# Causal attention on one core: quarters of the weighted values at other places among the turned score banks, second normalisation at another place in VectorE's list

## The chip, the cores and the metric

The kernel runs on one core of one Trainium2 chip. The metric is the time of the whole program on the device in microseconds (us), the median of several runs. A profiled execution gives the trace from which the rows come: TensorE (PE, with its weight loads PEld), VectorE (DVE), ScalarE (ACT), GpSimd (POOL) and SyncE (SP) each work through their own list of instructions in order and meet at semaphores.

## What is computed

The program is a chain of four blocks on 16 sequences of 256 positions and 128 channels: causal attention, a routed feed-forward, a gated scan and six layers of local attention, each with a residual and a normalisation. Only the first block is changed:

```
qkv = x @ W_qkv + b_qkv              # 16 heads of 8 channels
att = softmax(where(causal, q k^T / sqrt(8), -inf))
y = att @ v
x = layernorm(x + y @ W_proj + b_proj)
```

## The kernel before

`causal_attention` (lines 47 to 544) takes the 16 sequences through a pipeline of slots. In slot k the sequence k is projected and its row maxima are found, the sequence p = k - 1 has its scores computed again in turned form and its exponentials taken, t = k - 2 has its weighted values, normalisation and output projection, and u = k - 3 has the end of its layer norm. Each engine's list for one slot is written out in a function `slot`; slots 0 to 3 stand alone, slots 4 to 15 run in a loop of two, and three further slots (16 to 18) drain the pipeline. Steps of sequences that don't exist are left out, so slots 2 to 15 are the 14 that hold both a new sequence k and a sequence t.

TensorE's slot has two halves. The first: projection jobs 0 and 1 of sequence k, the turned maxima, the variance matmul, job 2, and then a loop over the 12 turned score banks of p (`scores_turned`, lines 181 and 185 with the mask `a_mask_k`; `SCORE_JOBS` says which heads each holds). Among these banks stand projection jobs 3 to 7 (`QK_AFTER`: behind banks 1, 3, 5, 7 and 9; line 163) and the eight quarters of the weighted values of t (`V_AFTER`; `attend`, line 242). Quarters 0, 1 and 4, 5 multiply the exponentials with V into bank 6, quarters 2, 3 and 6, 7 sum them into bank 7; quarters 4 to 7 write the same two banks again, so quarter 4 waits until the first normalisation has read them (`y_ready`). The half ends with the V projection (`values`, line 173). In the second half TensorE makes the 12 score banks of k (`scores`, mask `a_mask_q`) in four PSUM banks that are used in turn: bank 4 waits for the first row maximum, and so on. The output projection of t (`output`, line 264) stands behind bank 6 and waits for both normalisations; the mean matmul (line 271) stands behind bank 9.

ScalarE (`exponentials`, line 339) takes the exponential of each turned bank, and among those, at the places of `QK_AFTER`, the steps that split q and k in bf16 pieces: `second_piece` (line 328) of job n - 2 and `first_piece` (line 315) of job n. GpSimd sums `third_piece` (line 383). VectorE's rests (`rest_of`, line 424, two instructions for each of eight jobs) come between: the rest of a job needs its first piece, and GpSimd's sum of the job two before. The order of VectorE is: rests 0 to 2 with the maxima taken off q, the layer norm of u, rests 3 and 4, the first normalisation (`normalised(t, 0)`: a reciprocal of 128x512 at line 479 and a multiplication into `a_Y` at line 481), rests 5 to 7, the V copy (`values`, line 433), and the 12 row maxima (line 450), among which stand the second normalisation, the residual (line 500) and the centring (line 508). It ends with five small instructions that cut the maxima in pieces (lines 459 to 467). The attention stage issues no DMA in its slots; SyncE clears rows in DRAM beside its start.

Of the kernel before, what the change touches and what calls it, by code (L numbers as in the profile page):

```python
# [46 lines left out]
def causal_attention(nc, dram, X, rows_dram):  # L47
# [8 lines left out]
    with ExitStack() as ctx:  # L56
# [46 lines left out]
        def wait(eng, name, seq, per=1, part=None):  # L103

            if isinstance(seq, int) and not 0 <= seq < SEQS:
                return
            eng.wait_ge(s[name], seq * per + (per if part is None else part))
# [5 lines left out]
        def live(seq):  # L113
            return not isinstance(seq, int) or 0 <= seq < SEQS
# [12 lines left out]

        SCORE_JOBS = [(i, j) for j in (1, 2, 0) for i in range(4)]
        QK_AFTER = {1: 3, 3: 4, 5: 5, 7: 6, 9: 7}
        V_AFTER = {0: (0,), 2: (1,), 4: (2, 3), 8: (4,), 10: (5, 6), 11: (7,)}  # L130

        @block.sync
        def _(sp):
# [13 lines left out]
        def _(pe):  # L147
# [3 lines left out]
            def project(k, par, job):  # L151

                if not live(k):
                    return
                if job == 0:
                    wait(pe, "xf_ready", k)
                    wait(pe, "v_ready", k - 1)
                if job == 1:
                    wait(pe, "rest_ready", k - 1, 16)
                if job >= 2:  # L160
                    wait(pe, "rest_ready", k, 16, 2 * job - 2)
                for g in range(2):
                    mm = nc.tensor.matmul(banks[4 + job % 2][:, 256 * g:256 * g + 256],
                                          Wqk[:, job // 4, 2 * (job % 4) + g, :], xf[:, par, :], start=True, stop=True)
                mm.then_inc(s["qk_done"], 1)
# [58 lines left out]
            def attend(t, par, quarter):  # L224

                if not live(t):
                    return
                gp, what, g = quarter // 4, quarter // 2 % 2, quarter % 2
                if quarter == 0:
                    wait(pe, "pt_ready", t, jobs)  # L230
                    wait(pe, "std_ready", t - 1)
                    wait(pe, "v_ready", t)
                if quarter == 2:
                    wait(pe, "xc_ready", t - 1)
                if quarter == 4:
                    wait(pe, "y_ready", t, 2, 1)
                bank, at, G = banks[6 + what], 256 * g, 2 * gp + g
                for tile in range(2):
                    for i in range(4):
                        w = ones[:] if what else V[:, par, tile, 4 * G + i, :]  # L240
                        rhs = PTa[:, par, i, G, :] if tile == 0 else PTb[:, par, i, G, :]
                        mm = nc.tensor.matmul(bank[32 * i:32 * i + 32, at + 128 * tile:at + 256], w, rhs,
                                              start=tile == 0, stop=tile == 1, skip_group_check=True)
                mm.then_inc(s["pv_done"], 1)
# [34 lines left out]
            def slot(k, par):  # L279
# [6 lines left out]
                for job in range(jobs):  # L286
                    scores_turned(p, was, job)
                    if job in QK_AFTER:
                        project(k, par, QK_AFTER[job])
                    for quarter in V_AFTER.get(job, ()):  # L290
                        attend(t, par, quarter)
# [114 lines left out]
        def _(dve):  # L406
# [5 lines left out]
            def rest_of(k, job):  # L412

                if not live(k):
                    return
                wait(dve, "first_ready", k, 16, 2 * job + 2)
                if job >= 2:
                    wait(dve, "split_ready", k, 8, job - 1)
                else:
                    wait(dve, "split_ready", k - 1, 8, job + 7)  # L420
                for g in range(2):
                    G = 2 * (job % 4) + g
                    cols = slice(256 * g, 256 * g + 256)
                    nc.vector.scalar_tensor_tensor(rest[:, job % 2, cols], banks[4 + job % 2][:, cols],
                                                   qk_bias[:, job // 4, G:G + 1], first[:, job % 2, cols], ALU.add, ALU.add)\
                        .then_inc(s["rest_ready"], 1)

            def values(k, par):
                if not live(k):
                    return  # L430
                wait(dve, "v_done", k)
                wait(dve, "pv_done", k - 2, 8)
                nc.vector.tensor_tensor(V[:, par, :, :, 0:A_DH], banks[4][:, 0:256].rearrange("p (t h d) -> p t h d", t=2, d=A_DH),
                                        v_bias[:].rearrange("p (h d) -> p h d", d=A_DH).unsqueeze(1).to_broadcast([128, 2, A_HEADS, A_DH]),
                                        ALU.add).then_inc(s["v_ready"], 1)

            def row_maxima(k, job):
                if not live(k):
                    return
                i, j = SCORE_JOBS[job]  # L440
                wait(dve, "s_done", k, jobs, job + 1)
                if job == 0:
                    wait(dve, "piece_ready", k - 1, 5)
                heads = mx[:].rearrange("p t (g i) -> p t g i", i=4)
                if j == 0:
                    dst, src = heads[:, 0, :, i], banks[job % 4][:].rearrange("p (g t) -> p g t", g=4)
                else:
                    dst = heads[:, 1, 2 * (j - 1):2 * j, i]
                    src = banks[job % 4][:].rearrange("p (g t) -> p g t", g=2)
                nc.vector.tensor_reduce(dst, src, AX_X, ALU.max).then_inc(s["max_ready"], 1)  # L450
# [18 lines left out]
            def normalised(p, gp):  # L469

                if not live(p):
                    return
                wait(dve, "pv_done", p, 8, 4 * gp + 4)
                if gp == 1:
                    wait(dve, "y_ready", p, 2, 1)
                else:
                    wait(dve, "y_ready", p - 1, 2)
                    wait(dve, "out_done", p - 1)
                nc.vector.reciprocal(rsum[:], banks[7][:]).then_inc(s["rsum_ready"], 1)
                wait(dve, "rsum_ready", p, 2, gp + 1)  # L480
                nc.vector.tensor_tensor(Y[:, 2 * gp:2 * gp + 2, :].rearrange("p g t -> p (g t)"), banks[6][:], rsum[:], ALU.mult)\
                    .then_inc(s["y_ready"], 1)

            def take_maxima_off(p, was, half):

                if not live(p):
                    return
                wait(dve, "s_done", p, jobs)
                for t in range(2):
                    wait(dve, "mt_done", p, 4, 2 * half + t + 1)  # L490
                    part = qs[:, was, 4 * half:4 * half + 4, 128 * t:128 * t + 128]
                    nc.vector.tensor_tensor(part, part, banks[2 * half + t][:].rearrange("p (g t) -> p g t", g=4), ALU.add)\
                        .then_inc(s["q_aug"], 1)
# [16 lines left out]
            def layernorm(t):  # L510
                if not live(t):
                    return
                wait(dve, "std_ready", t)
                nc.vector.reciprocal(rstd[:], std[:]).then_inc(s["rstd_ready"], 1)
                wait(dve, "rstd_ready", t)
                nc.vector.tensor_tensor(X[:, t, PAD:], xc[:], rstd[:], ALU.mult).then_inc(s["x_ready"], 1)
                wait(dve, "x_ready", t)

            def slot(k, par):
                p, t, u = k - 1, k - 2, k - 3  # L520
                rest_of(k, 0)
                take_maxima_off(p, 1 - par, 0)
                rest_of(k, 1)
                take_maxima_off(p, 1 - par, 1)
                rest_of(k, 2)
                layernorm(u)
                rest_of(k, 3)
                rest_of(k, 4)
                normalised(t, 0)
                rest_of(k, 5)  # L530
                rest_of(k, 6)
                rest_of(k, 7)
                values(k, par)
                for job in range(jobs):
                    row_maxima(k, job)
                    if job == 2:
                        normalised(t, 1)
                    if job == 8:
                        residual(t)
                    if job == 11:  # L540
                        centred(t)
                pieces_of_maxima(k)

            run(dve, slot)


# [2214 lines left out]
```

## Time and profile before

| | |
|---|---|
| median of 3 runs | 4941.85 us (4931.88 to 4949.79) |
| profiled execution, device time | 4947.01 us |
| its span, first to last instruction | 4945.2 us |
| TensorE busy in the span | 86% |
| VectorE busy in the span | 79% |
| attention stage | about 0 to 713 us of the span |

The busy shares are means over stages with different limits, and a matmul counts as busy for as long as the trace models it, also at half rate. What a change in one stage is worth is read from the waits and the order of that stage. In a timeline a row is a run of like instructions (x8 is eight of them), and the number in brackets is the idle time of the engine ahead of it and what ended it; a run's duration is from the start of its first to the end of its last, so on TensorE, where instructions overlap, the distance between two starts is the better measure of a step.

### The profile page before, as it was taken

To read this page: it belongs to the slowest core of one execution; us is meant where nothing else is said; L and a number is where in the kernel's file an instruction comes from. 1 tells how busy PE (TensorE), PEld (TensorE's weight loads), DVE (VectorE), ACT (ScalarE), POOL (GpSimd) and SP (SyncE) were. 2 spreads that over 40 slices of the span, in tenths; PEclk is the share of its full clock that TensorE was granted. 3 is DMA by queue.
4 is the path that set the end of the run, shared out by engine and by line. 5 is a ranking of instruction groups with operands and counts; after the bars stand their busy time and mean duration, and the time that the engine had idled before them with its cause. 6 is when DMAs were issued, how large, how long until landed. Compare 5 with 4: busy or idle time off the path is not lost. (4 is left out here: it accounts for less than half of the span.)

```text
span 4945.2 us, 190997 instructions
## 1 busy us (share of the span) xinstructions
PE 4260.3 (86%) x74084; PEld 3406.5 (69%) x74097; DVE 3918.9 (79%) x6558; ACT 3412.9 (69%) x5995; POOL 2760.6 (56%) x3213
## 2 busy tenths in 40 slices
PE   7999965797545899989998899989998899989996
PEld 4444432574323788877887788878887788878884
DVE  5777756644357899978998799978998799978996
ACT  5555521353324789878997799878997799878994
POOL 3222213542223677666776677666776677666771
PEclk9998977898767999999999999999999999999997
DMA  3000004352201211121112111121111111111110
GB/s 146 1 0 0 0 0 131 105 200 74 83 28 39 55 42 46 42 65 42 47 44 58 43 46 47 42 65 42 43 44 55 48 47 47 50 52 43 46 47 29
DMA packets 142030, 257.58 MB, mean 52 GB/s; under 512 B 34160, under 2 KB 56944, under 8 KB 137072
## 3 DMA queue, kind: packets, MB, share of 16 engines
q1 hardware_dynamic: 133520, 235.49, 16.2%
q0 software_dynamic: 8192, 17.84, 1.2%
q8 instruction: 201, 3.29, 0.3%
q14 instruction: 117, 0.96, 0.1%
HBM read 70.76 MB, written 44.04 MB: 23 GB/s over the span
## 5 line engine op out<-in xcount | busy, mean ns | idle before, releaser
L2465 POOL TENSOR_TENSOR d_rc<-d_rc,d_rs 128x512 f32<-128x512 f32 x768 | 964.6, 1278 | 556.2 <-DVE d_rs L2548 539.5
L2475 POOL TENSOR_TENSOR d_rc<-d_rc,d_inv 128x1024 f32<-128x1024 f32 x384 | 723.4, 1905 | 162.9 <-DVE d_inv L2569 162.5
L2031 PE MATMUL d_pair<-d_W_high,d_xs_high 128*128 128x512 f32 x1152 | 529.7, 460 | 111.9 <-DVE d_W_low L2534 41.1
L2548 DVE TENSOR_TENSOR d_rc<-d_pair,d_rot 128x512 f32<-128x512 f32 x768 | 527.9, 687 | 109.3 <-ACT d_sq L2280 89.3
L2280 ACT ACTIVATE d_sq<-d_pair 128x512 f32<-128x512 f32 x768 | 436.5, 597 | 142.9 <-PE d_pair L2031 127.4
L2548 DVE TENSOR_TENSOR d_rs<-d_pair,d_rot 128x512 f32<-128x512 f32 x768 | 522.5, 680 | 0.0
L2031 PE MATMUL d_pair<-d_W_high,d_xs_low 128*128 128x512 f32 x1152 | 468.9, 407 | 0.0
L2031 PE MATMUL d_pair<-d_W_low,d_xs_high 128*128 128x512 f32 x1152 | 468.6, 407 | 0.0
L2558 DVE TENSOR_REDUCE d_ss<-d_sq 128x16 f32<-128x1024 f32 x384 | 448.2, 1208 | 0.3 <-ACT d_sq L2280 0.3
L2178 PE MATMUL d_pair<-d_OT,d_Wo 128*128 128x128 f32 x3072 | 380.5, 278 | 0.0
L2075 PE MATMUL d_pair<-d_ident,d_rc 128*128 128x128 f32 x3072 | 367.9, 273 | 1.0 <-ACT d_sq L2280 1.0
L2178 PEld LDWEIGHTS d_pair<-d_OT,d_Wo 128*128 128x128 f32 x3072 | 364.2, 195 | 0.1
L2031 PEld LDWEIGHTS d_pair<-d_W_high,d_xs_high 128*128 128x128 f32 x1152 | 223.5, 194 | 203.3 <-issue 114.8
L2150 PEld LDWEIGHTS d_pair<-d_VW,d_PT 64*32 64x32 f32 x18432 | 260.3, 107 | 147.2 <-issue 147.2
L2150 PE MATMUL d_pair<-d_VW,d_PT 64*32 64x64 f32 x18432 | 301.5, 230 | 65.2 <-issue 65.0
L2576 DVE TENSOR_REDUCE d_mx<-d_pair 128x16 f32<-128x1024 f32 x192 | 234.6, 1222 | 145.9 <-PE d_pair L2117 145.5
L2075 PEld LDWEIGHTS d_pair<-d_ident,d_rc 128*128 128x128 f32 x3072 | 343.2, 142 | 2.1 <-issue 1.7
L2117 PEld LDWEIGHTS d_pair<-d_KT,d_QT 64*32 64x32 f32 x24576 | 256.9, 105 | 119.6 <-issue 119.3
L2117 PE MATMUL d_pair<-d_KT,d_QT 64*32 64x64 f32 x24576 | 292.6, 226 | 43.3 <-issue 43.3
L2329 ACT ACTIVATE d_V<-d_pair 128x512 f32<-128x512 f32 x384 | 228.1, 594 | 146.5 <-PE d_pair L2150 110.7
L2150 PE MATMUL d_pair<-d_V,d_PT 64*32 64x64 f32 x6144 | 301.2, 231 | 6.4 <-issue 6.4
L2296 ACT ACTIVATE d_QT<-d_pair 128x1024 f32<-128x1024 f32 x192 | 196.9, 1025 | 154.2 <-PE d_pair L2075 154.2
(370 smaller groups left out, 11175.0 us busy)
## 6 DMA issues: line engine op xcount, KB each, us to landing
d_VW<-d_V SPq DMA_DIRECT2D x768, 128.0 KB
d_VW<-d_V SPq DMA_DIRECT2D x576, 64.0 KB
leaf_rows<-a_zeros SPq DMA_DIRECT2D x12, 1152.0 KB, 14.8
q_xrow<-leaf_rows SPq DMA_DIRECT2D x24, 576.0 KB
leaf_out<-q_yrow SPq DMA_DIRECT2D x24, 512.0 KB
d_W_whole<-Wqkv_dram SPq DMA_DIRECT2D x7, 1536.0 KB, 7.0
f_xrow<-leaf_rows SPq DMA_DIRECT2D x8, 576.0 KB, 3.7
b_table<-q_w_dram SPq DMA_DIRECT2D x4, 1024.0 KB, 8.6
```

Source lines behind the costliest of these rows:

```text
L2031: mm = nc.tensor.matmul(target, x_part[:, t.par, :], w_part[:, c, :], start=n == 0, stop=n == 2)
L2075: mm = nc.tensor.transpose(ps[:, hp // 4, (hp % 4) * 128:(hp % 4) * 128 + 128], source(hp), ident[:])
L2117: mm = nc.tensor.matmul(s_pair[WIN * w:WIN * w + WIN, odd, hp * DH:hp * DH + DH], QT[rows, hp, WIN * w:WIN * w + WIN], KT[rows, hp, at + W ...
L2150: mm = nc.tensor.matmul(o_pair[WIN * w:WIN * w + WIN, odd, hp * DH:hp * DH + DH], PT[rows, hp, WIN * w:WIN * w + WIN], window_values(t, w, ...
L2178: mm = nc.tensor.matmul(proj_bank[:, 0:128], Wo[:, hp, :], OT[:, hp, :], start=hp == 0, stop=hp == HP - 1)
L2280: nc.scalar.activation(sq[:, half, 512 * j:512 * j + 512], ps[:, j, :], ACT.Square).then_inc(s[f"s{qk}{j}_ready"], 1)
L2329: nc.scalar.activation(V[:, t.par, j, :], v_pair[:, j, :], ACT.Copy).then_inc(s[f"v{j}_ready"], 1)
L2465: nc.gpsimd.tensor_tensor(own[:, :, a, :], own[:, :, a, :], other[:, :, 1 - a, :], ALU.add).then_inc(s[f"add{qk}_ready"], 1)
L2475: nc.gpsimd.tensor_tensor(heads(rc[:, t.par, half, :]), heads(rc[:, t.par, half, :]), inv[:, t.par, half, :].unsqueeze(2).to_broadcast([12 ...
L2548: ins = nc.vector.tensor_tensor(heads(target), heads(ps[:, j, :]), rot[:, t.par, half, cs, :].unsqueeze(1).to_broadcast([128, HP, DH]), AL ...
L2558: nc.vector.tensor_reduce(ss[:, half, :], heads(sq[:, half, :]), AX_X, ALU.add).then_inc(s[f"ss{qk}_ready"], 1)
L2576: nc.vector.tensor_reduce(mx[:], s_pair[:].rearrange("p a (h n) -> p (a h) n", n=DH), AX_X, ALU.max)\
```

## The change

`V_AFTER` places quarter 1 behind bank 1 instead of 2, quarters 2 and 3 behind bank 3 instead of 4, quarter 4 behind bank 6 instead of 8, quarter 5 behind bank 7 and quarter 6 behind bank 8 (both stood behind 10), and quarter 7 behind bank 9 instead of 11. A projection job that stands behind the same bank goes ahead of the quarters. In VectorE's list the second normalisation of t goes from behind the third row maximum to ahead of the V copy. No instruction is added or left out, and the semaphores that each step waits for stay the same.

```
-        V_AFTER = {0: (0,), 2: (1,), 4: (2, 3), 8: (4,), 10: (5, 6), 11: (7,)}
+        V_AFTER = {0: (0,), 1: (1,), 3: (2, 3), 6: (4,), 7: (5,), 8: (6,), 9: (7,)}
@@ causal_attention, VectorE's slot
                 rest_of(k, 7)
+                normalised(t, 1)
                 values(k, par)
                 for job in range(jobs):
                     row_maxima(k, job)
-                    if job == 2:
-                        normalised(t, 1)
                     if job == 8:
                         residual(t)
```

## Rows read from the trace of the kernel before

**Rows 1.** Busy time by stretch: length, PE, PEld, DVE, ACT, POOL, PEclk, DMA, GB/s.

```profile
30.00:650.00 620.00, 558.33 (x4146) 299.03 (x4147) 449.92 (x711) 326.40 (x593) 159.05 (x154) 0.90 0.03 14
```

**Rows 2.** Waits of PE, 30 to 700 us: total us, times, longest.

```profile
PE a_bank L264 <- DVE a_Y L481: 39.2, 16, 4.2
PE a_bank L242 <- DVE a_Y L481: 15.2, 15, 4.3
```

**Rows 3.** Timeline of DVE, the V copies (start, us, engine, line, operation, wait).

```profile
97.56 0.42 DVE L433 TENSOR_TENSOR a_V<-a_bank,a_v_bias 128x256 f32<-128x256 f32 x1 [1.69 <-PE a_bank L173]
...
300.19 0.42 DVE L433 TENSOR_TENSOR a_V<-a_bank,a_v_bias 128x256 f32<-128x256 f32 x1 [1.76 <-PE a_bank L173]
343.49 0.42 DVE L433 TENSOR_TENSOR a_V<-a_bank,a_v_bias 128x256 f32<-128x256 f32 x1 [1.85 <-PE a_bank L173]
382.54 0.42 DVE L433 TENSOR_TENSOR a_V<-a_bank,a_v_bias 128x256 f32<-128x256 f32 x1 [1.76 <-PE a_bank L173]
...
628.55 0.42 DVE L433 TENSOR_TENSOR a_V<-a_bank,a_v_bias 128x256 f32<-128x256 f32 x1 [1.76 <-PE a_bank L173]
```

**Rows 4.** Busy time by stretch, columns as above, behind two output waits.

```profile
306.50:319.50 13.00, 12.66 (x39) 7.21 (x40) 8.06 (x17) 0.45 (x1) 0.61 (x1) 0.50 0.00 0
350.50:353.50 3.00, 3.00 (x8) 1.84 (x6) 1.80 (x4) 0.00 (x0) 0.00 (x0) 0.50 0.00 0
```

**Rows 5.** Timeline of PE, first half of a slot, 373 to 383 us.

```profile
373.13 0.39 PE L181 MATMUL a_bank<-a_mask_k,a_ident_b 128*128 128x512 bf16 x1
...
373.77 1.13 PE L163 MATMUL a_bank<-a_xf,a_Wqk 128*128 128x256 f32 x4
...
374.74 0.38 PE L181 MATMUL a_bank<-a_mask_k,a_ident_b 128*128 128x512 bf16 x1
...
375.88 0.64 PE L242 MATMUL a_bank<-a_PTa,a_V 128*32 128x256 f32 x8 [0.43 <-DVE a_Y L481]
...
376.67 0.39 PE L181 MATMUL a_bank<-a_mask_k,a_ident_b 128*128 128x512 bf16 x1
...
381.79 0.71 PE L173 MATMUL a_bank<-a_Wv,a_xf 128*128 128x128 f32 x4
...
382.34 0.38 PE L181 MATMUL a_bank<-a_mask_q,a_ident_b 128*128 128x512 bf16 x1
```

**Rows 6.** Timeline of DVE and ACT, the same slot, 370 to 380 us.

```profile
370.96 0.87 DVE L424 SCALAR_TENSOR_TENSOR a_rest<-a_bank,a_qk_bias,a_first 128x256 f32<-128x256 f32 x2 [1.41 <-POOL a_qs L383]
...
371.64 0.60 ACT L339 ACTIVATE a_PTa<-a_bank 128x512 f32<-128x512 f32 x1 [0.56 <-PE a_bank L185]
371.75 3.35 DVE L479 RECIPROCAL a_rsum<-a_bank 128x512 f32<-128x512 f32 x1
...
373.64 1.09 ACT L339 ACTIVATE a_PTa<-a_bank 128x512 f32<-128x512 f32 x2
...
375.13 0.69 DVE L481 TENSOR_TENSOR a_Y<-a_bank,a_rsum 128x512 f32<-128x512 f32 x1
...
375.74 1.75 DVE L424 SCALAR_TENSOR_TENSOR a_rest<-a_bank,a_qk_bias,a_first 128x256 f32<-128x256 f32 x4
...
379.90 0.88 DVE L424 SCALAR_TENSOR_TENSOR a_rest<-a_bank,a_qk_bias,a_first 128x256 f32<-128x256 f32 x2 [2.41 <-POOL a_ks L383]
```

**Rows 7.** Timeline of all engines, second half of a slot, 349 to 361 us.

```profile
349.82 2.48 DVE L450 TENSOR_REDUCE a_mx<-a_bank 128x2 f32<-128x512 f32 x4
349.96 3.38 PE L264 MATMUL a_bank<-a_Y,a_Wp 128*128 128x256 f32 x8 [2.20 <-DVE a_Y L481]
353.13 0.63 PE L181 MATMUL a_bank<-a_mask_q,a_ident_b 128*128 128x512 bf16 x1
...
360.22 0.24 DVE L467 CAST a_M<-a_mx_rest 128x32 bf16<-128x32 f32 x1
```

**Rows 8.** Timeline of PE in the first drain slot, 660 to 662 us.

```profile
660.04 0.64 PE L242 MATMUL a_bank<-a_PTa,a_V 128*32 128x256 f32 x8 [1.68 <-DVE a_Y L481]
...
661.76 0.61 PE L181 MATMUL a_bank<-a_mask_k,a_ident_b 128*128 128x512 bf16 x1
```

More of the change, by code:

```diff
@@ L129, in causal_attention @@
         QK_AFTER = {1: 3, 3: 4, 5: 5, 7: 6, 9: 7}
-        V_AFTER = {0: (0,), 2: (1,), 4: (2, 3), 8: (4,), 10: (5, 6), 11: (7,)}
+        V_AFTER = {0: (0,), 1: (1,), 3: (2, 3), 6: (4,), 7: (5,), 8: (6,), 9: (7,)}
         @block.sync
@@ L532, in slot @@
                 rest_of(k, 7)
+                normalised(t, 1)
                 values(k, par)
@@ L535, in slot @@
                     row_maxima(k, job)
-                    if job == 2:
-                        normalised(t, 1)
                     if job == 8:
```

## The prediction

> **What bounds the kernel now.** I read the stretches first. The attention stage fills 620 us of the 4945.2 us span, and in it TensorE is busy for 558.33 us, VectorE for 449.92 us, at a mean granted clock of 0.90 [rows 1]; the 4232 us behind the stage share no instruction with the change. No engine is full, so the stage is a chain that changes hands, and the list of waits says where: TensorE waits 39.2 us in 16 pieces for `a_Y` ahead of the output projection (line 264) and 15.2 us in 15 pieces ahead of a quarter of the weighted values (line 242) [rows 2]. Of the 16, 14 are in slots that also bring in a new sequence, 2.20 us each; the other two lie in the drain.
>
> Then the length of a slot, from one V copy to the next. From the first full slot (97.56) to the last (628.55) there are 14 copies, 13 periods, 530.99 us, so 40.85 us on average; a short slot is 382.54 - 343.49 = 39.05 us and a long one 343.49 - 300.19 = 43.30 us [rows 3]. The work is the same in both. The clock makes the difference: after each of the 14 output waits it falls to the lower level (1.2 of 2.4 GHz), for about 3 us in the short slot and for about 13 us in the long one; the two rows show a granted clock of 0.50 over 350.5 to 353.5 and over 306.5 to 319.5, and the other 12 look the same with lengths between [rows 4]. So a wait of TensorE is paid for twice here, as idle time and as half-rate work behind it.
>
> Last the order within a slot. Its first half (turned scores, exponentials, splitting q and k) ends with the V copy; its second half (scores, row maxima) ends with the cast that closes the pieces of the maxima. In the slot that I use, the first half begins at 360.46, when that cast (360.22 plus 0.24) ends [rows 7].
>
> **Quarters 1 to 3, each one score bank sooner.** TensorE issues the same work up to the end of score bank 5; banks 2, 3 and 4 come later by one quarter or by two. ScalarE hides it: the next exponentials wait their turn behind its splitting work, and only the one at 371.64 waited for a bank, bank 5, which is not moved [rows 6]. If the cover of bank 4 fails, a fraction of the 0.56 us of that wait is lost. I take nothing. The gain side is nothing as well: the first normalisation needs quarters 0 to 3, but VectorE reaches it only behind the rest of job 4 (it starts at 370.96 and the reciprocal follows at 371.75), and that rest waited for GpSimd, not for TensorE [rows 6].
>
> **Quarter 4, from behind bank 8 to behind bank 6.** This is the costly edit. Quarter 4 overwrites the banks that the first normalisation reads, so it waits until `a_Y` is written: the multiplication starts at 375.13 and the next instruction of VectorE at 375.74 [rows 6]. TensorE finishes bank 6 at 373.13, when bank 7 begins [rows 5]. Today it fills the time with bank 7 (0.64), projection job 6 (0.97) and bank 8 (0.64), then idles briefly and starts quarter 4 at 375.88 [rows 5]. After the change it stands from 373.13 to 375.88, 2.75 us, and the three steps, 2.25 us, come behind quarter 4. Queued behind the wait is the whole rest of TensorE's list, and for that wait exponential 7 in ScalarE's fixed order (it ran in the pair at 373.64), behind it splitting job 4, first piece 6, and so on through GpSimd's and VectorE's chain [rows 6].
>
> **Quarters 5 to 7, ahead of banks 8 to 11.** From the start of quarter 4 the list becomes: quarter 4 (0.79, from 375.88 to 376.67), bank 7, job 6, quarter 5, bank 8, quarter 6, bank 9, then projection job 7. That is 0.79 + 0.64 + 0.97 + 0.79 + 0.64 + 0.79 + 0.64 = 5.26 us, so job 7 starts at 381.14; today it starts one bank after 376.67, at 377.31 [rows 5]. The last rest of VectorE follows job 7 by 2.59 us today (379.90 less 377.31), which makes 383.73 after the change [rows 6]. The shift, 3.83 us, is larger than the 2.25 us because quarters 5 and 6 now lie ahead of job 7 as well.
>
> **Second normalisation ahead of the maxima.** It removes the wait of 2.20 us ahead of the output projection [rows 7], and moves 3.99 us of VectorE (reciprocal start 371.75 to next instruction 375.74 [rows 6]) to before the V copy. Quarter 7 is done by 382.9 (job 7 at 381.14, plus 0.97 and 0.79), so the normalisation runs at once: the rest of job 7 (0.88) ends at 384.6, the normalisation at 388.6, the V copy (0.42 [rows 3]) at 389.1, and the first maximum (0.62, a quarter of 2.48 [rows 7]) at about 389.75. Banks 0 to 3 are full by then and TensorE stands again, because bank 0 is read only then: behind quarter 7 lie banks 10 and 11 (1.28) and V (0.55, from 381.79 to 382.34 [rows 5]), to 384.7; four banks at 0.64 end at 387.3, and bank 4 can start only at 389.75. So the output wait is not removed; 2.45 us of idle time appear a few banks sooner. From there, at the full clock, three banks (1.94), the output projection (eight matmuls, two projection jobs' worth, 1.94) and bank 7 (0.64) end at 394.3. The rest of the half I take from the row: bank 7 was full at about 354.06 (it began at 353.13 at a mixed clock) and the half closed at 360.46, 6.40 us later [rows 7]. So the half ends at 400.7, and the slot takes 400.7 - 360.46 = 40.2 us, with no fall of the clock at all.
>
> **The clock.** The trace shows no slot with two such waits, so I bound it. Least: no fall, 40.2 us, a gain of 0.65 us on the mean of 40.85. A fall of the short kind costs 1.5 us: the output projection ran from 349.96 to 353.13, 3.17 instead of 1.94, and the mask matmul behind it another 0.24 (0.63 instead of 0.39 [rows 5, 7]). An average fall costs 1.8 us more (40.85 less 39.05), a long one 4.25 more (43.30 less 39.05) [rows 3]. Both new waits, 2.75 and 2.45 us, are longer than the 2.20 us that brought a fall 14 times in 14 [rows 4, 7]; and the drain slot shows quarter 4 itself waiting only 1.68 us, with a mask matmul of 0.61 us instead of 0.39 behind it, half rate [rows 5, 8]. I therefore count two falls: two short ones make 43.2, two average ones 46.8. I take one average and one short, less 0.3 us that falls into the waits themselves: 40.2 + 3.3 + 1.5 - 0.3 = 44.7 us, 3.85 us over the mean. TensorE is on the path in both places, so half-rate work there isn't hidden.
>
> The Trainium skill, in "TensorE: Matmul & The Clock Gate", section "Loop structure matters more than you think", says that copying a result out of PSUM by VectorE does not cool TensorE, and that long DMA waits do. By it neither new wait would cost clock, and the slot would stay at 40.2 us. The 14 waits on `a_Y` in this trace speak against it [rows 2, 4].
>
> **The sum.** 14 slots x 3.85 us = 54 us. In the drain slot the first normalisation comes one bank (0.64 us) sooner, since it waits for quarter 3 there: minus 1 us. Together 53 us. The profiled execution took 4947.01 us, 4945.2 of them span, 0.1% over the median of 4941.85, so I add to the median: 4995 us.
>
> **The rivals.** (1) The forecast: quarter 4 stands for the first normalisation and the clock falls. For it: VectorE's fixed order, and the row where quarter 4 already waits today even with 2.25 us of work ahead of it [rows 2, 5]. Chance 0.75, 4975 (two short falls) to 5025 (two average ones). (2) The waits are there but the clock stays up, or falls for one short stretch in a slot: 40.2 to 41.7 us, 14 x (-0.65 to 0.85), so 4933 to 4954, no change that can be told. Against it stand 14 falls in 14. Chance 0.16. The Trainium skill's sentence on "Loop structure matters more than you think" in "TensorE: Matmul & The Clock Gate" would give the 4933. (3) Faster: the first normalisation follows quarter 3 closely, so that the wait of 2.75 us at quarter 4 is not there. It needs `a_Y` by 373.13, that is a reciprocal before 369.1, and decides when the rest of job 4 is ready that soon. Then the slot is 40.2 - 2.75 = 37.5 us without a fall, 39.0 with one short one behind the second wait: 14 x (-3.4 to -1.85), 4894 to 4916. Against it: that rest waits for GpSimd's sum, which hangs on ScalarE's order, not on TensorE's [rows 6]. Chance 0.09.
>
> **How the numbers follow.** The likeliest case gives 4995. From 4940 to 5035 the range holds all of the forecast but its worst (5% above), and half of the second case. A difference within 0.3% (15 us) can't be told from none: faster 0.09, same 0.16, slower 0.75.
>
> **What would show it.** In the trace after: the wait ahead of the output projection gone in the 14 slots; instead waits of some 2.7 to 3.4 us for `a_Y` at line 242, about 14 x 2.9 = 40 us in all; exponential 7 separated from 6 by some 3 us; no wait of VectorE between the last rest and the reciprocal; V copies some 44.7 us apart; a mean clock under 0.90 in the stage. The forecast is wrong if quarter 4 does not wait or if the clock stays at full behind it.

## The result, and the profile after

The changed kernel takes 4997.37 us (median of 9 runs, 4988.88 to 5008.54) against 4946.43 us of the kernel before in 10 runs: a ratio of 1.0108, 95% interval 1.0092 to 1.0124, some 51 us slower. The profiled execution has a span of 4992.6 us. The forecast was 4995 us.

The loss is made in the attention stage. The first instruction behind the stage that both traces show, the memset of `n_mean_w`, starts at 713.4 us before and at 769.2 us after: 55.8 us. The stages behind it have the same code; in this pair of profiles they took 8.4 us less.

The waits of TensorE from 30 to 700 us in the changed kernel (total us, times, longest) answer to [rows 2]:

```profile
PE a_bank L242 <- DVE a_Y L481: 37.7, 14, 3.1
PE a_bank L181 <- DVE a_mx L450: 29.8, 14, 2.3
PE a_bank L254 <- DVE a_M L467: 10.4, 14, 0.8
```

The 14 waits ahead of the output projection (line 264) are gone. In their place quarter 4 waits 14 times, 2.7 us on average, and a score bank of the second half waits 14 times for the first row maximum, 2.13 us. The V copies are later and farther apart (timeline of VectorE; [rows 3] before):

```profile
106.70 0.41 DVE L433 TENSOR_TENSOR a_V<-a_bank,a_v_bias 128x256 f32<-128x256 f32 x1
...
379.47 0.41 DVE L433 TENSOR_TENSOR a_V<-a_bank,a_v_bias 128x256 f32<-128x256 f32 x1
424.12 0.41 DVE L433 TENSOR_TENSOR a_V<-a_bank,a_v_bias 128x256 f32<-128x256 f32 x1
...
694.11 0.41 DVE L433 TENSOR_TENSOR a_V<-a_bank,a_v_bias 128x256 f32<-128x256 f32 x1
```

From the first to the last are 13 periods, (694.11 - 106.70) / 13 = 45.19 us a slot, against 40.85. The first half of a slot, all engines, answers to [rows 5] and [rows 6]:

```profile
405.69 3.35 DVE L479 RECIPROCAL a_rsum<-a_bank 128x512 f32<-128x512 f32 x1
...
406.98 0.39 PE L185 MATMUL a_bank<-a_qs,a_ks 51*128 51x256 bf16 x2
...
407.81 0.60 ACT L339 ACTIVATE a_PTa<-a_bank 128x512 f32<-128x512 f32 x1
409.07 0.69 DVE L481 TENSOR_TENSOR a_Y<-a_bank,a_rsum 128x512 f32<-128x512 f32 x1
...
409.81 0.64 PE L242 MATMUL a_bank<-a_PTa,a_V 128*32 128x256 f32 x8 [2.45 <-DVE a_Y L481]
...
411.24 1.94 PE L163 MATMUL a_bank<-a_xf,a_Wqk 128*128 128x256 f32 x4
411.35 0.60 ACT L339 ACTIVATE a_PTa<-a_bank 128x512 f32<-128x512 f32 x1 [2.94 <-PE a_bank L185]
...
413.11 1.08 PE L242 MATMUL a_bank<-a_PTa,a_V 128*32 128x256 f32 x8
...
416.76 1.13 PE L163 MATMUL a_bank<-a_xf,a_Wqk 128*128 128x256 f32 x4
...
419.34 0.87 DVE L424 SCALAR_TENSOR_TENSOR a_rest<-a_bank,a_qk_bias,a_first 128x256 f32<-128x256 f32 x2 [4.10 <-POOL a_ks L383]
...
420.13 3.35 DVE L479 RECIPROCAL a_rsum<-a_bank 128x512 f32<-128x512 f32 x1
```

Bank 6 is full, quarter 4 stands for 2.45 us until `a_Y` is written, exponential 6 starts at 407.81 and exponential 7 only at 411.35. Behind the wait the clock is low: job 6 takes 1.94 us where it took 1.13, quarter 5 1.08 where it took 0.64. Job 7 starts 6.95 us behind quarter 4 (416.76 less 409.81); 5.26 had been worked out for the full clock. The last rest, and with it the second reciprocal, follow job 7. Then the second half, which answers to [rows 7]:

```profile
424.45 3.70 DVE L450 TENSOR_REDUCE a_mx<-a_bank 128x2 f32<-128x512 f32 x6
425.19 0.61 PE L181 MATMUL a_bank<-a_mask_q,a_ident_b 128*128 128x512 bf16 x1 [2.11 <-DVE a_mx L450]
...
428.43 3.69 PE L264 MATMUL a_bank<-a_Y,a_Wp 128*128 128x256 f32 x8
```

The output projection no longer waits, but it runs at half rate all the same (3.69 us, where it takes 1.99 at the full clock in e4 below): the clock fell behind the wait ahead of bank 4.

### The profile page after: what moved, and what is told of

The parts are those of the page before. It is cut to its first block and busy times, and to the rows that moved or that the text cites. A ratio compares the mean times of both kernels' runs of the same rounds, so it can differ in the third digit from the quotient of the medians.

```text
span 4992.6 us, 191003 instructions
## 1 busy us (share of the span) xinstructions
PE 4280.4 (86%) x74084; PEld 3407.5 (68%) x74097; DVE 3917.0 (78%) x6558; ACT 3417.9 (68%) x5995; POOL 2755.6 (55%) x3213
```

## The experiments

All kernels are built on the two of the change. Slot lengths are from the first to the last of the 14 V copies, over 13; "stage end" is the start of the `n_mean_w` memset in the profiled execution; the ratio is to the kernel before.

| kernel | median us | ratio, 95% interval | slot us | stage end us |
|---|---|---|---|---|
| before | 4946.43 | | 40.85 | 713.4 |
| after | 4997.37 | 1.0108 (1.0092 to 1.0124) | 45.19 | 769.2 |
| e1 quarters only | 4989.98 | 1.0110 (1.0095 to 1.0124) | 44.90 | 763.0 |
| e2 normalisation only | 4943.61 | 1.0006 (0.9995 to 1.0017) | 40.84 | 714.1 |
| e3 after, waits filled | 4917.27 | 0.9957 (0.9940 to 0.9974) | 40.64 | 714.0 |
| e4 before, wait filled | 4870.05 | 0.9858 (0.9841 to 0.9875) | 38.12 | 674.1 |
| e5 quarter 4 late | 4936.52 | 1.0005 (0.9994 to 1.0016) | 41.04 | 711.4 |
| e6 quarter 4 alone | 4993.99 | 1.0103 (1.0079 to 1.0126) | 45.25 | 777.6 |
| e7 short reciprocal | 4928.45 | 0.9983 (0.9972 to 0.9994) | 41.07 | 702.8 |
| e8 normalisation only, filled | 4862.09 | 0.9842 (0.9822 to 0.9862) | 37.96 | 671.6 |
| e9 as e8, delay behind the stage | 4924.15 | 0.9979 (0.9965 to 0.9993) | 37.97 | 712.9 |
| e10 quarter 4 alone, its wait filled | 4958.17 | 1.0043 (1.0025 to 1.0061) | 44.32 | 762.1 |

The medians of before on the chips of the three later groups were 4937.87 (e1 to e4), 4935.18 (e5 to e8) and 4937.09 us (e9, e10).

**Which of the two edits.** e1 has the change of `V_AFTER` alone:

```
+        V_AFTER = {0: (0,), 1: (1,), 3: (2, 3), 6: (4,), 7: (5,), 8: (6,), 9: (7,)}
```

> The new places of the quarters, with the second normalisation left among the row maxima as before. Theory (the loss comes from quarter 4 waiting for the first normalisation, and from half-rate work behind that wait): quarter 4 waits 2.4 to 3.1 us for a_Y in 14 slots, the output projection still waits 2.2 us, so the time is at or above that of the whole change, 4990 to 5015 us. Rival (the loss comes from the second normalisation standing ahead of the V copy): within 10 us of the kernel before, 4936 to 4956 us.

e2 has the new place of `normalised(t, 1)` alone:

```
                 rest_of(k, 7)
+                normalised(t, 1)
                 values(k, par)
...
-                    if job == 2:
-                        normalised(t, 1)
```

> The second normalisation ahead of the V copy, with the quarters at their old places. Theory: quarter 4 waits as before (0.4 to 1.1 us), the output wait of 2.2 us turns into a wait of about 2 us ahead of score bank 4, and the time stays within 12 us of the kernel before, 4935 to 4958 us. Rival (this edit is the loss): 4985 to 5005 us.

The quarters alone make the whole loss (1.0110), the normalisation alone makes none (1.0006), so the rival that blamed the normalisation falls. TensorE's waits from 30 to 700 us in e1:

```profile
PE a_bank L242 <- DVE a_Y L481: 39.0, 14, 3.1
PE a_bank L264 <- DVE a_Y L481: 17.2, 14, 1.6
PE a_bank L181 <- POOL a_ks L383: 10.4, 17, 1.0
```

and from 30 to 650 us in e2:

```profile
PE a_bank L181 <- DVE a_mx L450: 28.6, 14, 2.1
...
PE a_bank L242 <- DVE a_Y L481: 9.2, 13, 1.1
```

In e1 quarter 4 waits as in the changed kernel; its output wait is 1.2 us on average instead of 2.2, because a score bank ahead of it already waits some 0.6 us for GpSimd's last sum (`a_ks`), which follows the late job 7, and in some slots the banks behind that wait run at half rate. The time came out at the lower edge of what was expected. In e2 the wait ahead of the output projection only became a wait ahead of score bank 4, of the same size, 14 times.

**Which of the quarters.** e5 leaves quarters 1 to 3 and the normalisation at their new places and puts quarter 4 back; e6 moves quarter 4 alone in the kernel before:

```
+        V_AFTER = {0: (0,), 1: (1,), 3: (2, 3), 8: (4,), 9: (5,), 10: (6,), 11: (7,)}   (e5)
+        V_AFTER = {0: (0,), 2: (1,), 4: (2, 3), 6: (4,), 10: (5, 6), 11: (7,)}          (e6)
```

> The changed kernel, but with quarter 4 back behind bank 8 and quarters 5, 6 and 7 behind banks 9, 10 and 11; quarters 1 to 3 and the second normalisation stay at their new places. Theory (the loss is in quarter 4's wait and in what it pushes back; quarters 1 to 3 cost nothing): quarter 4 waits 0.4 to 1.1 us again and the time is within 15 us of the kernel before. Rival (moving quarters 1 to 3 or the normalisation has its own part in the loss): 4960 us or more.

> The kernel before with quarter 4 alone moved, from behind bank 8 to behind bank 6. Theory (the wait is the larger part): quarter 4 waits 2.7 to 3.4 us, projection job 7 comes 2.25 us later, the clock falls behind it, and the time is 30 to 55 us above the kernel before, 4968 to 4995 us. Rival (quarters 5 and 6 ahead of projection job 7 are the loss, the wait is hidden): within 12 us of the kernel before.

e5 is level with the kernel before, e6 as slow as the changed one. So quarter 4 alone carries the loss, and quarters 1 to 3 cost nothing. TensorE's waits in e6, from 30 to 720 us:

```profile
PE a_bank L242 <- DVE a_Y L481: 41.2, 14, 3.3
PE a_bank L264 <- DVE a_Y L481: 30.8, 14, 2.2
```

It has two waits in each slot, as the changed kernel has, and 4.40 us more per slot than the kernel before. Its median is 58.8 us above that of the kernel before on the same chip, a little beyond the 30 to 55 us that were expected.

**The wait itself.** e7 is the changed kernel with a first normalisation that is through sooner:

```
+                if gp == 0:
+                    nc.vector.reciprocal(rsum[:, 0:128], banks[7][:, 0:128]).then_inc(s["rsum_ready"], 1)
+                    wait(dve, "rsum_ready", p, 2, 1)
+                    nc.vector.tensor_tensor(Y[:, 0:2, :]... , banks[6][:]... ,
+                                            rsum[:, 0:128].unsqueeze(1).to_broadcast([128, 4, 128]), ALU.mult)...
+                    return
```

> The changed kernel with a first normalisation that takes the reciprocal of 128 columns instead of 512 and uses them for all four column blocks (three quarters of the reciprocals of that half are left out). The reciprocal of 3.35 us should take about 0.85 us, so a_Y comes 2.5 us sooner. Theory: the wait of quarter 4 shrinks to 0.6 us or less, the first of the two falls of the clock goes, a slot takes 39.5 to 41.5 us instead of 45.2 and the time is 4915 to 4945 us. Rival (the order behind quarter 4, not its wait, is the loss): 4980 us or more.

Timeline of VectorE in e7, and TensorE's waits from 30 to 700 us:

```profile
374.91 0.94 DVE L480 RECIPROCAL a_rsum<-a_bank 128x128 f32<-128x128 f32 x1
375.89 0.69 DVE L482 TENSOR_TENSOR a_Y<-a_bank,a_rsum 128x512 f32<-128x512 f32 x1
```

```profile
PE a_bank L181 <- DVE a_mx L450: 29.8, 14, 2.3
...
PE a_bank L242 <- DVE a_Y L482: 6.0, 7, 1.9
```

With the order of the changed kernel untouched, the reciprocal is 2.4 us shorter, the wait at line 242 falls from 37.7 to 6.0 us, and the slot from 45.19 to 41.07 us. 4.1 us come back for 2.4 us of reciprocal, and the clock falls once in a slot instead of twice, only behind the wait ahead of bank 4 (its mean from 100 to 640 us is 0.91, against 0.88 in the changed kernel); how the rest divides into half-rate work and delayed steps this run alone doesn't show. That VectorE simply has less to do is not the reason: e5 has the reciprocal at its full length and quarter 4 at its old place, and its slot is as short (41.04 us).

**The clock.** e3 and e4 fill waits with matmuls whose result nobody reads:

```
+            def fill(k, bank, count):
+                for _ in range(count):
+                    nc.tensor.matmul(bank[:], ident_b[:], mask_q[:].unsqueeze(1).to_broadcast([128, 2, 256]), start=True, stop=True, ...)
...
+                        if quarter == 4 and live(k) and live(t):       # e3, ahead of attend
+                            wait(pe, "pt_ready", p, jobs, 4)
+                            fill(k, banks[3], 10)
...
+                    if job == 3 and live(k) and live(t):               # e3, behind scores
+                        wait(pe, "rest_ready", k, 16)
+                        fill(k, banks[5], 8)
...
                     if job == 6:
+                        if live(k) and live(t):                        # e4, ahead of output
+                            wait(pe, "rest_ready", k, 16)
+                            fill(k, banks[5], 8)
                         output(t)
```

> The changed kernel with idle matmuls added (their result is overwritten and unused): 10 of the 128x512 mask matmul into the bank that is next free ahead of quarter 4, and 8 into bank 5 ahead of score bank 4, so that TensorE works where it waited and both waits shrink by about 2 us without ending sooner. Theory (half of the loss is the clock that falls behind the two waits): the clock stays at full in the stage, a slot takes 40 to 41 us and the time is 4930 to 4950 us. Rival (the idle time and the later projection job are the whole loss, the clock is only a sign of it): 4990 to 5005 us, unchanged.

> The kernel before with 8 idle matmuls of the 128x512 mask (result overwritten and unused) into bank 5 ahead of the output projection, where TensorE waited 2.2 us in 14 slots. Theory (each wait is paid again as half-rate work): no fall of the clock, slots of 37.5 to 38 us instead of 40.85, so 40 to 47 us less, 4897 to 4908 us. Rival (the clock costs nothing because VectorE or ScalarE hides the slower matmuls): 4940 to 4952 us.

Busy time from 100 to 640 us (columns as in [rows 1]; the ninth figure is the granted clock), first of the kernels before and after, then of e3 and e4:

```profile
100.00:640.00 540.00, 485.39 (x3661) 261.29 (x3661) 395.06 (x606) 282.14 (x508) 133.24 (x130) 0.90 0.00 0
```

```profile
100.00:640.00 540.00, 462.93 (x3314) 238.01 (x3314) 355.73 (x550) 262.80 (x464) 121.82 (x119) 0.88 0.00 0
```

```profile
100.00:640.00 540.00, 510.00 (x3934) 262.05 (x3933) 394.88 (x612) 290.17 (x512) 135.86 (x133) 1.00 0.00 0
```

```profile
100.00:640.00 540.00, 495.93 (x4002) 262.03 (x4000) 414.53 (x631) 291.71 (x523) 135.34 (x134) 0.99 0.00 0
```

The fills add work and shorten the slot: by 4.55 us in the changed kernel (to 40.64, as expected), by 2.73 us in the kernel before (to 38.12, expected 37.5 to 38). A short wait is left behind most of the fills (in e3 all 14 score banks 4 still wait, 4.2 us together), so it is not the fills that set when the work behind them starts. Both whole times came out lower than expected, by 13 and 27 us. In e4 that part lies behind the stage: its profiled execution is the median one, and its stage ends 39.3 us sooner, about as expected. For e3 the trace can't tell: its profiled execution took 4933.96 us, which is inside the range. In e4 the output projection (now line 270) follows the fill (line 227) and runs at the full clock, 1.99 us instead of the 3.38 of [rows 7]; the rest of that half runs at full rate too:

```profile
332.47 1.90 PE L227 MATMUL a_bank<-a_mask_q,a_ident_b 128*128 128x512 bf16 x8
334.00 0.69 DVE L490 TENSOR_TENSOR a_Y<-a_bank,a_rsum 128x512 f32<-128x512 f32 x1
...
334.75 1.99 PE L270 MATMUL a_bank<-a_Y,a_Wp 128*128 128x256 f32 x8 [0.37 <-DVE a_Y L490]
```

So the clock is a cost of its own, not only a sign of the wait. The V copies of e4 show one thing more:

```profile
328.27 0.42 DVE L442 TENSOR_TENSOR a_V<-a_bank,a_v_bias 128x256 f32<-128x256 f32 x1 [1.85 <-PE a_bank L173]
...
350.33 0.43 DVE L525 TENSOR_TENSOR X<-a_xc,a_rstd 128x256 f32 x1
...
365.68 0.43 DVE L442 TENSOR_TENSOR a_V<-a_bank,a_v_bias 128x256 f32<-128x256 f32 x1 [1.76 <-PE a_bank L173]
...
389.33 1.37 DVE L525 TENSOR_TENSOR X<-a_xc,a_rstd 128x256 f32 x1 [0.18 <-DVE a_rstd L523]
...
404.62 0.42 DVE L442 TENSOR_TENSOR a_V<-a_bank,a_v_bias 128x256 f32<-128x256 f32 x1 [1.85 <-PE a_bank L173]
```

With the clock at full, short and long slots still take turns: 37.41 and 38.94 us here. So some 1.5 us of the difference between short and long slots are not the clock's; 0.9 of them stand in one instruction of VectorE, the multiplication into `X`, which takes 0.43 us in one slot and 1.37 in the next.

e8 puts the fill of e3's second place into e2:

> The second normalisation ahead of the V copy, quarters at their old places, and 8 idle matmuls (result overwritten and unused) into bank 5 ahead of score bank 4, where that order waits about 2 us. Theory (with the clock held, the two places of the second normalisation are worth about the same): slots of 37.3 to 38.5 us, 4865 to 4905 us. Rival (the new place delays the row maxima by more than it saves): slots above 39 us, 4915 us or more.

With 37.96 us a slot it is level with e4 (38.12), and its whole time is 3 us under the expected range: with the clock held, the place of the second normalisation makes no difference that I can tell. Both beat both kernels of the change; e8 has the lowest median of all, 0.9842.

**One of two waits filled.** e10 is e6 with 10 fills ahead of quarter 4 alone.

> The kernel e6_quarter4_alone (only quarter 4 moved, behind bank 6) with 10 idle matmuls (result overwritten and unused) into the bank that is next free ahead of quarter 4, so that its wait is filled and the one ahead of the output projection is not. Theory: the 2.25 us by which projection job 7 is late stay, the fall of the clock behind quarter 4 goes; a slot takes 42 to 43.7 us instead of 45.25, the whole 4950 to 4975 us. Rival (the clock has no part in what quarter 4 costs): 4985 to 5000 us.

The whole time is in the expected range. The slot of the profiled execution is not: 44.32 us, only 0.93 less than in e6. The wait that was left, ahead of the output projection (timeline of TensorE), still brings the clock down:

```profile
372.15 3.78 PE L270 MATMUL a_bank<-a_Y,a_Wp 128*128 128x256 f32 x8 [2.20 <-DVE a_Y L490]
```

Busy time by stretch, e10 and then e6 (columns as above):

```profile
372.00:385.00 13.00, 12.76 (x39) 7.29 (x40) 8.06 (x17) 0.55 (x2) 0.61 (x1) 0.50 0.00 0
416.00:421.00 5.00, 3.76 (x9) 2.68 (x9) 3.54 (x6) 0.00 (x0) 0.00 (x0) 0.50 0.00 0
```

```profile
336.50:339.50 3.00, 3.00 (x8) 1.81 (x6) 1.66 (x3) 0.00 (x0) 0.00 (x0) 0.50 0.00 0
...
541.00:549.00 8.00, 7.88 (x36) 4.08 (x37) 1.73 (x5) 3.97 (x7) 1.15 (x1) 0.50 0.00 0
```

In e10 the clock falls once in a slot, for some 13 us in one slot and for 5 us or a little more in the next; in e6 it falls behind each of the two waits, for some 3 to 10 us.

What filling one of two waits is worth is not settled. By these traces it is a fifth of filling both (0.93 against 4.55 us a slot). By the medians, each against the kernel before on its own chip, it is about half: e6 lies 58.8 us above and e10 21.1, some 38 us less, while the changed kernel lies 50.9 us above and e3 20.6 below, some 72 us less. The profiled execution of e10 is the slowest of its ten (4974.85 us, median 4958.17), so its slot may be longer than that of a usual one.

**The stages behind.** e4 and e8 gained 68 and 73 us on the medians of their groups, but only 39.3 and 41.8 at the stage end. e9 adds a delay to e8:

```
             run(pe, slot)
+            fill(0, banks[0], 200)
```

> The kernel e8_normalisation_filled (normalisation ahead of the V copy, old quarters, 8 idle matmuls ahead of score bank 4) with 200 more idle matmuls in a row on TensorE at the end of the attention stage, some 43 us in which nothing else runs. It asks why the stages behind the attention stage, which are the same code, took 4187 to 4194 us in the two fastest kernels and 4218 to 4232 us in the others. If that belongs to the kernel's text (its place in memory, its loads), they take 4180 to 4200 us again and the whole 4895 to 4910 us; if it belongs to the time at which they begin (this run begins them at 710 us like the kernel before), they take 4218 to 4232 us and the whole 4930 to 4950 us.

From stage end to the end of the span e9 took 4925.8 - 712.9 = 4212.9 us, in neither range. This isn't settled (last section).

## Why the prediction was right, and where it was off

**Quarter 4.** The step held: 14 waits of 2.7 us (2.75 was worked out, 2.9 with the longer ones), exponential 7 starting 3.5 us behind exponential 6. e6 and e7 show that this wait carries the loss.

**Quarters 1 to 3** cost nothing, as argued; e5 confirms it.

**Quarters 5 to 7.** The prediction let their place ahead of job 7 add to the loss (a shift of 3.83 instead of 2.25 us). As an extra cost this step failed: e6 leaves them at their old places and its slot is as long (45.25 to 45.19 us), and e1, which differs from e6 only in the other quarters, has 44.90. Work that is moved ahead of job 7 is missing behind it: the output wait is 2.2 us in e6 and 1.2 in e1.

**Second normalisation.** It turned one wait into another, as worked out (2.45 us expected, 2.13 measured), and is worth nothing alone (e2).

**The clock.** The order without a fall was put at 40.2 us; e3 shows 40.64. Two falls were put at 4.5 us a slot; 45.19 - 40.64 = 4.55. For the kernel before, e4 gives 38.12 without the falls, so they cost 2.73. The loss of 4.34 us a slot is then about 2.5 of order and 1.8 of clock. The size of the falls was a choice between bounds, and that it came out so close is partly luck. One reading under it was wrong: the prediction put the whole difference between a short and a long slot down to the clock, and e4 has some 1.5 us of it at the full clock; an average fall costs 2.73 us, not the 3.3 that were reckoned. The stretches differ in length from slot to slot as well. The rule of the Trainium skill that I had weighed ("TensorE: Matmul & The Clock Gate", "Loop structure matters more than you think") is about a copy out of PSUM behind which the next matmuls follow immediately; applied to waits too, it would have put the slot near 40 us. Here waits of 2 to 3 us for a result that VectorE takes out of PSUM did bring the clock down.

**The drain** was mis-sized: minus 1 us in the sum, minus 6.5 in the trace. The last cast of the pieces of the maxima starts at 646.24 before and at 708.56 after, which leaves 67.2 and 60.6 us to the stage end. In the first drain slot the second reciprocal comes sooner (10.84 us behind the first, before 12.23), since quarter 7 no longer stands behind the last banks, and part of the drain runs at the full clock where it ran at half, as this mean matmul (0.70 us, before 1.22):

```profile
728.30 3.36 DVE L479 RECIPROCAL a_rsum<-a_bank 128x512 f32<-128x512 f32 x1 [6.76 <-PE a_bank L242]
...
736.60 0.70 PE L271 MATMUL a_bank<-a_r,a_mean_w 128*128 128x256 f32 x2 [0.58 <-DVE a_r L500]
```

The slots were underestimated (3.85 for 4.34 us) and the drain overestimated; the two errors partly cancel. The later stages gave back another few microseconds, which no step foresaw.

## What to carry to other kernels

Where an engine works through a fixed list, ask of every moved step what it waits for at its new place, and what stood between it and that wait before: two banks and a projection job had covered the first normalisation. A wait of TensorE was paid for twice in this stage, and moving it to another place in the list didn't help (e2); filling it with matmuls that nobody reads held the clock and made the stage some 40 us shorter (e4, e8). With one of two waits filled, the clock still fell behind the other (e10).

## What the runs showed of the hardware that I had not expected

The length of a low stretch is not set by the wait ahead of it alone. Behind the same output wait of 2.20 us the clock stayed at 0.50 for some 3 us in one slot of the kernel before and for some 13 in another [rows 4], and in e10 for 5 us or a little more and 13 by turns. What decides it, no run here shows.

The stages behind the attention stage, the same code in all kernels, took 4218.0 to 4231.8 us in the profiles of the kernels without added matmuls, and 4187.3 (e8), 4194.1 (e4), 4211.0 (e10), 4212.9 (e9) and 4218.2 us (e3) in those with them. Each figure is of one execution, and the executions of e9 alone spread over 24 us, so its 4212.9, 5 us under the lowest without added matmuls, decides nothing. The granted clock behind the stage is 0.94 in e4, e8 and e9 and 0.93 in all the others, so a part of the gain may be the clock's. Whether the kernel's text, its start or something else decides is open; the gains of e4 and e8 beyond 39 to 42 us should not be put down to the fill itself.
